# Splitting ReLU outputs and passed messages into half-precision pairs straight from PSUM, in a two-layer graph network

### What is the reference?

```python
h = jnp.maximum(_layernorm(x, axis=-1), 0.0)
c = jax.nn.relu(_bn(_conv1d(hT, conv1_w, 0), ...))            # 1x1 convolution
x_conv = jax.nn.relu(_bn(_conv1d(c, conv2_w, 8), ...) + hT)   # 17 taps
s = h @ w_se.T + b_se
A = jnp.exp(-dist(s)) * adj
msg = jax.nn.relu(h @ w_msg.T + b_msg)
x_nmp = jnp.einsum('bnm,bmd->bnd', A, msg)                    # the passed messages
gi = concat([x_conv, x_nmp]) @ w_ih.T + b_ih
gh = h @ w_hh.T + b_hh
r = sigmoid(gi_r + gh_r); z = sigmoid(gi_z + gh_z)
out = x + (1 - z) * tanh(gi_n + r * gh_n) + z * h
```

### What was edited?

ScalarE writes the high halves itself, as float16, from PSUM: `h_hi` with ReLU and `n_hi` with the scale. VectorE forms `h_lo` and `n_lo` in one instruction from PSUM and the high half. So the float copies in `evac`, and VectorE's casts, are gone, and with them the wait of ScalarE for VectorE before it used a place of `evac` again; TensorE now waits for the low halves before it overwrites the PSUM banks. The high half of the convolution's output, `xc_hi`, is cast by ScalarE in place of VectorE. In `evaluate`, the first part of the transform of the second channel half, which runs before messages 0 and 1, has two instructions, and four have moved behind those messages.

```diff
 def hidden(b, c):                      # ScalarE
     act.wait_ge(pe_h, 4 * b + i + 1)
-    wait(act, n_done, 4 * (b - 1) + i + 1)
-    nc.scalar.activation(evacuated(i), by_phase(ps[:, BANK_H[i], :]), ACT.Relu).then_inc(act_h, 1)
+    wait(act, g_dlo, 4 * (b - 1))
+    nc.scalar.activation(h_hi[:, b % 2, c, (i % 2) * HALF:(i % 2 + 1) * HALF], ps[:, BANK_H[i], :], ACT.Relu).then_inc(act_h, 1)
 def first_conv(b, m):
-    act.wait_ge(h_done, 4 * b + i + 1)
+    wait(act, sum_done, C * (b - 1) + m + 1)
 def conv2_relu(m):                     # both ReLUs, then
+    for r in range(H):
+        act.wait_ge(act_xc, 4 * b + 2 * m + r + 1)
+        nc.scalar.activation(xc_hi[:, m, r * HALF:(r + 1) * HALF], c2f[:, r], ACT.Copy).then_inc(xc_hi_done, 1)
 # passed messages, ScalarE
-    act.wait_ge(sum_done, C * (b + 1))
-    nc.scalar.activation(evacuated(i), by_phase(ps[:, BANK_NMP[h][d], :]), ACT.Copy, scale=1.0 / ASCALE).then_inc(act_nmp, 1)
+    if i == 0:
+        act.wait_ge(pe_dist, PIECES * (b + 1))
+    nc.scalar.activation(n_hi[h][:, d * HALF:(d + 1) * HALF], ps[:, BANK_NMP[h][d], :], ACT.Copy, scale=1.0 / ASCALE).then_inc(act_nmp, 1)
 def hidden(b, p, chunk):               # VectorE
     dve.wait_ge(act_h, 4 * b + i + 1)
-    nc.vector.tensor_copy(by_phase(h_hi[:, p, c, cut]), evacuated(i)).then_inc(h_hi_done, 1)
-    dve.wait_ge(h_hi_done, 4 * b + i + 1)
-    nc.vector.tensor_tensor(by_phase(h_lo[:, p, c, cut]), evacuated(i), by_phase(h_hi[:, p, c, cut]), ALU.subtract).then_inc(h_done, 1)
+    nc.vector.scalar_tensor_tensor(h_lo[:, p, c, cut], ps[:, BANK_H[i], :], 0.0, h_hi[:, p, c, cut],
+                                   ALU.max, ALU.subtract).then_inc(h_done, 1)
 def evaluate(b, c, part):
     combine(rows_at(6, 1), x[:, 2:4, now], 1.0, x[:, 0:2, later], ALU.subtract)
-    ...                                # four more in part 0
     return
+combine(rows_at(0, 1), mid, -4.25, high, ALU.add)      # now in part 1
+combine(rows_at(2, 1), mid, -1.25, high, ALU.add)
+...
 def split_conv2(m):
-    dve.wait_ge(act_xc, i + 1)
-    nc.vector.tensor_copy(xc_hi[:, m, cut], c2f[:, r]).then_inc(xc_hi_done, 1)
     dve.wait_ge(xc_hi_done, i + 1)
 def split_nmp(i):
     dve.wait_ge(act_nmp, 4 * b + i + 1)
-    nc.vector.tensor_copy(by_phase(n_hi[h][:, cols]), evacuated(i)).then_inc(n_hi_done, 1)
-    dve.wait_ge(n_hi_done, 4 * b + i + 1)
-    nc.vector.tensor_tensor(by_phase(n_lo[h][:, cols]), evacuated(i), by_phase(n_hi[h][:, cols]), ALU.subtract).then_inc(n_done, 1)
+    nc.vector.scalar_tensor_tensor(n_lo[h][:, cols], ps[:, BANK_NMP[h][d], :], 1.0 / ASCALE, n_hi[h][:, cols],
+                                   ALU.mult, ALU.subtract).then_inc(n_done, 1)
 # TensorE, ahead of the next first convolution
-    wait(pe, act_nmp, 4 * b)
+    wait(pe, n_done, 4 * b)
 # TensorE, ahead of the first gate, the second gate, and the third
-    pe.wait_ge(act_h, 4 * b + 6)
+    pe.wait_ge(h_done, 4 * b + 6)
-    pe.wait_ge(act_h, 4 * (b + 2))
+    pe.wait_ge(h_done, 4 * (b + 2))
-pe.wait_ge(act_nmp, 4 * (b + 1))
+pe.wait_ge(n_done, 4 * (b + 1))
```

More of the change, by code:

```diff
@@ L721, in build @@
         ln_xn = sem("ln_xn")
-        h_hi_done = sem("h_hi_done")
         h_done = sem("h_done")
@@ L735, in build @@
         xc_done = sem("xc_done")
-        n_hi_done = sem("n_hi_done")
         n_done = sem("n_done")
@@ L921, in first_conv @@
                     if i == 2 * m:
-                        wait(act, sum_done, C * (b - 1) + m + 1)
                         nc.scalar.activation(evac[:, m, 4, 0:V], ps[:, BANK_CONV1[i], 0:V], ACT.Relu, bias=bn_shift[:, m:m + 1],
@@ L1131, in evaluate @@
                     combine(rows_at(6, 1), x[:, 2:4, now], 1.0, x[:, 0:2, later], ALU.subtract)
[L1132 to L1137, removed]
-                    return
+                    return
+                combine(rows_at(0, 1), mid, -4.25, high, ALU.add)
+                combine(rows_at(2, 1), mid, -1.25, high, ALU.add)
+                after(2)
+                combine(rows_at(6, 1), rows_at(6, 1), 5.25, rows_at(4, 1), ALU.add)
+                after(3)
+                combine(rows_at(0, 1), low, 1.0, rows_at(0, 1), ALU.add)
                 after(4)
```

### What does the profiler show before the change?

The page is one execution under the profiler, slowest core; times in us unless marked ns, Lnnn a source line. Parts: engine busy times, 40 slices in busy tenths (PEclk is TensorE's granted clock), DMA queues, the critical chain, the costliest instruction groups (busy, mean ns, idle before and its releaser), DMA issues.

```text
span 2218.2 us, 33797 instructions
## 1 busy us (share of the span) xinstructions
PE 2065.1 (93%) x12965; PEld 1296.2 (58%) x13076; DVE 1682.2 (76%) x3213; ACT 840.7 (38%) x1470; POOL 597.3 (27%) x494
## 2 busy tenths in 40 slices
PE   6539999999999999999999999999999999999998
PEld 5416465574746556474756657475665747565564
DVE  5976786878777788878778787877878787786863
ACT  3314344343434334343433434343443434344341
POOL 3204132241313223231313324131332413132230
PEclk9759999999999999999999999999999999999999
DMA  6111021120302112120212212021211203121021
GB/s 214 56 47 57 30 82 53 39 87 20 102 22 88 47 54 81 27 93 15 91 43 67 67 29 96 10 96 39 72 63 29 96 10 101 34 81 53 20 67 39
DMA packets 68904, 134.02 MB, mean 60 GB/s; under 512 B 8453, under 2 KB 12165, under 8 KB 68741
## 3 DMA queue, kind: packets, MB, share of 16 engines
q1 hardware_dynamic: 66102, 129.22, 18.1%
q10 hardware_dynamic: 2640, 2.62, 0.4%
HBM read 114.58 MB, written 17.24 MB: 59 GB/s over the span
## 4 chain that ended last, share of the span: by engine, by line
PE 54%; DVE 29%; issue 7%; ACT 4%; another core or an unknown queue 1%; POOL 1%; DVEq 0%; ACTq 0%
PE ps L1556 23%; PE ps L1404 18%; DVE mix L1118 13%; PE ps L1504 7%; PE ps L1461 2%; DVE seq_hi L1159 2%; PE ps L1489 1%; DVE c2f L1250 1%; DVE h_lo L1094 1%; DVE c2f L1265 1%; DVE E L1290 1%; DVE LT L1290 1%; DVE xc_lo L1279 1%; PE ps L1430 1%
## 5 line engine op out<-in xcount | busy, mean ns | idle before, releaser
L1556 PE MATMUL ps<-seq_hi,w_hi 128*128 128x256 f16 x1856 | 507.7, 274 | 24.1 <-DVE seq_lo L1161 18.0
L1556 PE MATMUL ps<-seq_lo,w_hi 128*128 128x256 f16 x1856 | 507.2, 273 | 0.0
L1556 PE MATMUL ps<-seq_hi,w_lo 128*128 128x256 f16 x1856 | 506.6, 273 | 0.0
L879 POOL TENSOR_TENSOR a_lo<-E,a_hi 128x512 f16<-128x512 f32 x256 | 331.3, 1296 | 586.4 <-ACT a_hi L954 586.4
L1212 DVE SCALAR_TENSOR_TENSOR E<-E,adj 128x512 f32<-128x512 f32 x256 | 203.3, 804 | 247.7 <-ACT E L945 247.7
L945 ACT ACTIVATE E<-ps,nsq 128x512 f32<-128x512 f32 x256 | 176.0, 687 | 390.8 <-POOL a_lo L879 270.9
L1556 PEld LDWEIGHTS ps<-seq_lo,w_hi 128*128 128x128 f16 x1856 | 181.7, 98 | 65.0 <-issue 0.3
L1556 PEld LDWEIGHTS ps<-seq_hi,w_hi 128*128 128x128 f16 x1856 | 181.1, 98 | 56.7 <-issue 9.5
L886 POOL TENSOR_TENSOR a_hi<-h_hi,a_lo 128x512 f32<-128x512 f16 x32 | 46.7, 1477 | 619.0 <-ACT a_lo L1030 619.0
L1556 PEld LDWEIGHTS ps<-seq_hi,w_lo 128*128 128x128 f16 x1856 | 181.2, 98 | 23.4
L873 POOL TENSOR_TENSOR m_lo<-mf,m_hi 128x256 f16<-128x256 f32 x128 | 115.8, 918 | 292.8 <-ACT m_hi L932 291.6
(11 more groups left out here) (199 smaller groups left out, 3790.7 us busy)
## 6 DMA issues: line engine op xcount, KB each, us to landing
adj<-in_adj_t SPq DMA_DIRECT2D x256, 256.0 KB, 2.9
xrow<-in_x SPq DMA_DIRECT2D x16, 512.0 KB
tr<-in_x SPq DMA_DIRECT2D x32, 256.0 KB, 3.1
out<-c2f SPq DMA_DIRECT2D x32, 256.0 KB, 2.3
out<-tr SPq DMA_DIRECT2D x32, 256.0 KB, 2.2
xrow<-in_x SPq DMA_DIRECT2D x16, 484.0 KB
c2f<-in_x SPq DMA_DIRECT2D x32, 242.0 KB
w_raw<-in_weights SPq DMA_DIRECT2D x8, 512.0 KB, 4.5
```

Source lines behind the costliest of these rows:

```text
L879: nc.gpsimd.tensor_tensor(a_lo[:, j % T], E[:, j % 2], a_hi[:, j % T], ALU.subtract).then_inc(pool_alo, 1)
L1556: ins = nc.tensor.matmul(ps[:, group, at:at + V], w[:, col:col + P], v[:, k, row, shift:shift + V], start=(first_one and i == 0), stop=(la ...
```

### How fast was the old version?

| what | value |
|---|---|
| device time, median of 3 | 2220.55 us (2219.41 to 2221.5) |
| profiled execution: its time, its span | 2219.98 us, 2218.2 us |
| TensorE matmul busy | 2065.1 us, 93% of the span |
| VectorE busy | 1682.2 us, 76% |
| ScalarE busy | 840.7 us, 38% |
| GpSimd busy | 597.3 us, 27% |
| granted TensorE clock, mean | 0.98 of full speed |

### Faster or slower?

New time over old: 0.9817, so faster.

The changed kernel takes 2179.02 us (median of 4, 2177.79 to 2180.32) against 2219.98 us beside it: ratio 0.9817, interval 0.9805 to 0.9828, 41 us faster.

A forecast was written before the change was run, and what follows sets the result against it. The prediction took TensorE to bound the kernel, idling in steady batches only at the second gate and the messages. 15 batches at 1.4 us, 21 us, plus about 1.7 us in the first batch gave 2198 us, range 2191 to 2211.

The forecast's parts named there:

- The stop at the second gate: Second gate, each batch: cutting the reuse of evac lets TensorE start about 1.4 us earlier; 15 batches, 21 us.
- Of the message waits I expect nothing back: TensorE's message waits on VectorE, 26.4 us in 30: no gain, the reordered transform moves the wait to messages 4 and 5.
- The start: First batch: the casts that VectorE loses, four at 0.42 us, shorten the path by about 1.7 us.
- the low halves come in time: End of a batch: VectorE's last h_lo lands near 885.3 to 885.5, where TensorE falls free for the second gate.
- The other way that the forecast named: Second gate: VectorE still ends its last h_lo at 888.3, TensorE starts 1.4 us later in 15 batches, 2241 us; slower 0.04.
- once the wait is cut, the casts buy nothing more in a steady batch: Batches after the first: the casts that VectorE loses shorten nothing else on the path.
- ScalarE's added copies are free: ScalarE: its extra copies fall where it has slack.

### Why was the prediction wrong?

The forecast was 2198 us, in a range of 2191 to 2211, as the sum of 21 us from one stop of TensorE and 1.7 us in the first batch. The direction was right; 2179 us lies below the range. Of the 19 us or so that were missed, about 12 are a term that the forecast put at nothing, the order of the transform; about 6 are the size of the stop, and about 2 the start. Term by term:

- **The stop at the second gate: mechanism right, mis-sized.** The main cause of the gain is that TensorE no longer stops once a batch ahead of the second gate, which overwrites PSUM banks that hold the next batch's h. Before, ScalarE could not empty the last PSUM bank of the next batch's h until VectorE had split the passed messages out of the same float buffer. With that reuse alone cut in the old kernel, all casts kept, the time fell from 2221.17 to 2194.24 us and a steady batch from 128.00 to 126.34 us. The forecast took 1.4 us a batch; it was worth 1.66. The profile showed 1.48 us of idle. A stop costs more than the idle beside it: matmuls of 512 columns were issued every 0.216 us and shown as 0.379 us long, so a stop also loses the overlap of 0.16 us. The first batch's stop was 2.0 us, and there the same edit gained 3.8 us (125.47 to 121.64). 14 times 1.66 and 3.8 is 27 us, in place of 21. Cutting the wait is enough, but it isn't the only way: with the old wait put back in the changed kernel, where VectorE has no casts, a batch grew by only 0.17 us.
- **"Of the message waits I expect nothing back": the step that failed.** The messages are made by TensorE in pairs and taken out of PSUM by VectorE, between the instructions of its transform. The forecast said that with the transform reordered VectorE's work until messages 2 and 3 is the same, so TensorE's wait only moves to messages 4 and 5. The wait did move: TensorE stopped twice for VectorE's message results before (1.29 and 0.46 us), and once now, at messages 4 (1.14 us). But the same instructions of VectorE, from the transform of the second channel half to message 2, took 14.58 us in place of 15.37, because their length depends on what GpSimd does meanwhile. Four transform instructions, which read two operands from SBUF, took 4.43 us beside GpSimd's difference (`a_hi<-h_hi,a_lo`, 2.96 us), against 2.51 us with that cut to 8 of 512 columns. The message instructions, with one operand in PSUM, take 0.41 us beside it and elsewhere. The new order puts those of messages 0 and 1 there, and two transform instructions in place of four. These two are still slowed (2.26 us in place of 1.30), so only 0.8 of the 1.92 us came back. With the order alone undone the kernel took 2193.24 us, and a batch 126.36 us in place of 125.55; with GpSimd's difference cut to 8 columns, the old order had the shorter stretch (13.45 against 14.09 us). This term is about 12 us (15 times 0.8), forecast as zero. The instruction lengths stood in the old trace; the forecast counted instructions and didn't ask who ran beside them. The Trainium skill states this in "SBUF — State Buffer", section "Who interferes with whom": a VectorE instruction with two SBUF inputs contends with a GpSimd instruction that reads SBUF, and one with at most one SBUF input, outside the 2-port perf modes, does not. By that rule, the trace agrees, with the 4.43 against 2.51 us and the unchanged 0.41 us.
- **The start: 3.5 us in place of 1.7.** The forecast counted four lost casts of VectorE ahead of the first batch. The first transposes already came 0.9 us earlier, ahead of anything changed; no run explains that, and it can be chance: in the old kernel with only the reuse cut, whose start is the old one, they came 1.4 us later (128.42 in place of 127.04). From the first transposes to TensorE's first use of h it is 1.15 us less (5.01 in place of 6.16, and still 6.15 with only the reuse cut and all casts kept); this is what the forecast took as 1.7. The first convolution then gained another 1.45 us with the clock, which the forecast did not have: its first pairs of matmuls took 1.03 us before (issued 0.43 us apart, the lower level, 1.2 GHz; granted clock 0.60 from 133 to 137 us) and 0.60 us now (0.216 us apart, 2.4 GHz; granted clock 1.00 from 131 to 135 us), after an idle wait of 2.51 us before and 1.41 us now.
- **Point right: the low halves come in time.** TensorE now waits for the last h_lo in place of the ReLU; it ends at 867.35, and TensorE is free at 867.49. The other way that the forecast named, that VectorE would end it no earlier and make every batch 1.4 us longer, didn't come about: VectorE ends the last h_lo 1.20 us after its last message piece (867.35 less 866.15), before 2.13. The margin is thin: TensorE's weight load already waited 0.24 us for that h_lo, and with the old wait put back in the changed kernel, where h_lo ends later, a batch grew by 0.17 us.
- **Point right: once the wait is cut, the casts buy nothing more in a steady batch.** VectorE's busy time fell by 91 us. But the old kernel with only the reuse cut, all casts kept, and the changed kernel with only the order undone, all casts gone, have nearly the same batch, 126.34 and 126.36 us.
- **Point right: ScalarE's added copies are free.** Its busy time rose by 26 us, and none of TensorE's waits in a steady batch is put down to it.

27 us from the gate, 12 from the order and 3.5 at the start make about the 42.2 us between the two profiled spans.

### What carries over to other kernels?

Look at what holds a stop, not at the work saved: another buffer for the same float copies gave 27 us with every cast still in place. Where VectorE bounds a stretch, count its instructions at the lengths they have beside GpSimd. Here, moving the ones that read PSUM under a GpSimd instruction, and some with two SBUF operands away from it, shortened the stretch by 0.8 us with no work removed; with that GpSimd instruction cut short, the same order made it 0.64 us longer. And price a stop of TensorE at its idle plus the overlap of the matmuls around it (here 1.48 plus 0.16 us), and look for slow matmuls behind it.

### What did the runs show of the hardware that was not expected?

A single transform instruction of 128x514 float32 took 0.68 us alone and up to 1.65 us beside GpSimd's difference; GpSimd's two halves of it took 2.96 us there, and its two halves for the other channels, beside other work of VectorE, 2.28 us. The stop of 2.0 us in the first batch of the old kernel was followed by pairs of matmuls of 0.91 to 1.06 us for some 4 us, with a granted clock of 0.91 over the 20 us around it; the stops of 1.48 us in later batches were followed by pairs of 0.60 us. So the first one cost 3.8 us, about 1.7 of them in slow matmuls, and each later one 1.66.
